# A graph-attention layer on eight cores: the first head's softmax ahead of the other heads, and adjacency and message weights laid out turned

### Which function is being tuned?

```python
# x [16, 512, 256] f32, adj [512, 512] int32 (about 1.6% ones), 4 heads of 256
def gat(x, adj, W, a):                       # W [H, F, O], a [H, 2 O]
    Wh = einsum('bnf,hfo->bhno', x, W)
    f1 = einsum('bhno,ho->bhn', Wh, a[:, :O]); f2 = einsum('bhno,ho->bhn', Wh, a[:, O:])
    e = f1[:, :, :, None] + f2[:, :, None, :]
    e = where(e > 0, e, 0.01 * e)
    attn = softmax(where(adj > 0, e, -1e9), axis=-1)
    return einsum('bhnm,bhmo->bhno', attn, Wh)
def layer0(h):
    h = concat_heads(elu(gat(h, adj, W_heads, a_heads)))   # 4 heads -> 1024 features
    o = elu(gat(h, adj, W_out, a_out))                     # one more attention unit
    return layernorm(relu(o @ w1 + b1) @ w2 + b2 + o) * gamma + beta
def layer1(h):                               # W [256, 512] = [Wi | Wj]
    return deg * (h @ Wi.T + b) + adj @ (h @ Wj.T)          # deg = row sums of adj
x = x + layer0(relu(layernorm(x)))
return x + layer1(relu(layernorm(x)))
```

### Which lines change?

The program gets the transposed adjacency as one more input and the message weights transposed, so that no transposes of them run on TensorE; `adjacency_hi`, `adjacency_lo`, `edge_sums` and the two transpose functions go, and GpSimd splits the turned adjacency and the message weights' low part from SBUF. Rows without edges are found from the masked maximum of the first head instead of from sums of the adjacency. The first head's attention vector is split by itself, and gets a row and a column of features of its own, ahead of those of all heads. The adjacency is loaded right after the first head's weights. The node shifts go from VectorE to GpSimd, and the call lists of all engines are put in another order.

```diff
@@ sync: loads
             for h in range(H):
-                sp.dma_start(heads_w[:, :, h, :], ...).then_inc(ld_head[h], 16)
-            for k in range(2):
-                sp.dma_start(adj_w[k].bitcast(I32), adj[cols(k, N // 2), :]...).then_inc(ld_adj[k], 16)
+                sp.dma_start(heads_w(h), ...).then_inc(ld_head[h], 16)
+                if h == 0:
+                    for k in range(2):
+                        sp.dma_start(adj_w[k].bitcast(I32), adj[cols(k, N // 2), :]...).then_inc(ld_adj[k], 16)
...
+            sp.wait_ge(hT_psum, KC)
+            sp.wait_ge(wp_lo, H)
+            sp.wait_ge(wa_made, 2 * (H - 1) * KC)
+            for k in range(2):
+                sp.dma_start(turned_w[k].bitcast(I32), adj_turned[cols(k, N // 2), :]...).then_inc(ld_turned[k], 16)
...
+            sp.wait_ge(adj_lo, NT // 2)
+            for k in range(KC):
+                sp.dma_start(msg_w[:, k, :]..., W_msg_turned...[k]).then_inc(ld_msg, 16)
+            sp.wait_ge(adj_lo, NT)
+            for part, w in zip(ffn_w, (w1, w2)):
+                sp.dma_start(part, ...).then_inc(ld_late, 16)
@@ TensorE
+            def first_row():
+                pe.wait_ge(first_wa_set, 1)
+                to = bank("featrow", 0, first_lo, 1)
+                for k in range(KC):
+                    pe.wait_ge(hT_lo, k + 1)
+                    last = split3(to[0:2, :], cut(Wa_first, ALL, k), cut(hT, ALL, k), k == 0, k == KC - 1)
+                last.then_inc(first_psum, 1)
+
+            def first_column():
+                pe.wait_ge(first_lo, 1)
+                pe.wait_ge(first_hi, 1)
+                to = bank("featcol", 0, first_col_copied, 1)
+                for t in range(NT):
+                    last = mm(to[:, cols(t, 2)], featrow[1][:, cols(t)], pick[:, 1:3], ...)
+                last.then_inc(first_col_psum, 1)
...
             spread_attention_vectors(0)
             spread_attention_vectors(1)
+            make_hT(0)
             spread_attention_vectors(2)
             spread_attention_vectors(3)
-            make_hT(0)
+            first_row()
             project(0, 0, 0)
+            spread(0)
+            first_column()
+            project(0, 0, 1)
+            project(0, 1, 0)
             feature_rows(0)
-            transpose_adjacency(0)
-            transpose_adjacency(1)
-            transpose_adjacency(2)
-            spread(0)
-            feature_columns(0)
-            spread(1)
-            project(0, 0, 1)
-            transpose_adjacency(3)
-            project(0, 1, 0)
-            project(0, 1, 1)
             transposes(0, 0)
+            project(0, 1, 1)
             transposes(0, 1)
+            spread(1)
+            spread(2)
+            feature_columns(0)
             attention(0, 0)
-            spread(2)
             make_hT(1)
...
             project(0, 3, 1)
+            out_project(0, 0)
             transposes(2, 0)
-            transpose_message_weights(0)
-            out_project(0, 0)
-            transpose_message_weights(1)
-            transposes(2, 1)
             project(1, 0, 0)
@@ ScalarE
             round_ident()
             weights_hi(0)
             normalise_nodes(0)
+            split_hT(0, 0)
+            split_hT(0, 1)
             weights_hi(1)
             weights_hi(2)
-            split_hT(0, 0)
-            split_hT(0, 1)
-            edge_sums(0)
-            edge_sums(1)
             weights_hi(3)
+            first_hi_row()
             values_hi(0, 0, 0)
-            adjacency_float(0)
-            adjacency_float(1)
-            feature_rows(0)
-            adjacency_hi(0)
-            adjacency_hi(1)
-            adjacency_hi(2)
-            feature_columns(0)
+            first_column()
             leaky(0, (0, 1))
...
@@ VectorE
+            def split_first_wa():
+                first = wa[:, :, 0:2 * H:H]
+                dve.wait_ge(first_wa_made, 2 * KC)
+                nc.vector.tensor_copy(Wa_first[0][:, :, :], first).then_inc(first_wa_step, 1)
+                dve.wait_ge(first_wa_step, 1)
+                tt(Wa_first[1][:, :, :], first, f32(Wa_first[0][:, :, :]), ALU.subtract).then_inc(first_wa_set, 1)
...
             split_avec()
             node_statistics(0)
             weigh(0)
-            node_shifts(0)
+            split_first_wa()
+            make_mask(0)
+            make_mask(1)
+            lo_hT(0, 0)
+            lo_hT(0, 1)
             weigh(1)
             weigh(2)
-            lo_hT(0, 0)
-            lo_hT(0, 1)
+            first_lo_row()
             weigh(3)
+            masked(0, 0)
+            rows_with_edges(0)
             split_wa()
-            make_mask(0)
-            make_mask(1)
-            rows_with_edges(0)
+            maximum(0, 0)
+            masked(0, 1)
             rows_with_edges(1)
             values_lo(0, 0, 0)
-            node_statistics(1)
-            feature_lo(0)
-            adjacency_lo(0)
-            masked(0, 0)
-            maximum(0, 0)
-            masked(0, 1)
-            values_lo(0, 0, 1)
-            adjacency_lo(1)
-            adjacency_lo(2)
             maximum(0, 1)
             inverse(0, 0)
-            masked(1, 0)
-            adjacency_lo(3)
+            node_statistics(1)
             normalise_rows(0, (0, 1))
             inverse(0, 1)
-            node_shifts(1)
             normalise_rows(0, (2, 3))
-            masked(1, 1)
+            values_lo(0, 0, 1)
+            feature_lo(0)
             prob_lo(0, 0)
             prob_lo(0, 1)
             values_lo(0, 1, 0)
             values_lo(0, 1, 1)
+            prob_lo(0, 2)
+            masked(1, 0)
+            masked(1, 1)
+            prob_lo(0, 3)
             maximum(1)
@@ GpSimd
+            def split_adjacency(jt):
+                pool.wait_ge(adj_float, jt // 2 + 1)
+                ts(adjT[0][:, jt, :], turned_w[jt // 2][:, jt % 2, :], 1.0, 1.0, ALU.mult, ALU.mult).then_inc(adj_hi, 1)
+                pool.wait_ge(adj_hi, jt + 1)
+                tt(adjT[1][:, jt, :], turned_w[jt // 2][:, jt % 2, :], f32(adjT[0][:, jt, :]), ALU.subtract).then_inc(adj_lo, 1)
```

More of the change, by code:

```diff
@@ L30 @@
 MASKED = -float(2 ** 100)
+EDGELESS = -float(2 ** 99)
 OUT = "out"
@@ L56, in bank_of, with gnn_kernel @@
     if step == "row" and n < 2:
-        return AC[n]
+        return (4, 7)[n]
+    if step == "featrow":
+        return (3, 6, 3)[n]
     if step in LATE_BANKS:
         return LATE_BANKS[step][n]
-    return {"featrow": 3, "featcol": 0, "row": 3, "feat": 0, "deg": 1}.get(step, GA[n % 2])
-def gnn_kernel(nc, x, adj, W_heads, a_heads, W_out, a_out, w1, b1, w2, b2, ln_gamma, ln_beta, W_msg, b_msg, out):
+    return {"featcol": 0, "row": 3, "feat": 0, "deg": 1}.get(step, GA[n % 2])
+def gnn_kernel(nc, x, adj, adj_turned, W_heads, a_heads, W_out, a_out, w1, b1, w2, b2, ln_gamma, ln_beta, W_msg_turned, b_msg, out):
     NB, N, F = x.shape
@@ L147, in gnn_kernel @@
         ld_head = [sem(f"ld_head{h}") for h in range(H)]
+        ld_turned, ld_bmsg = [sem(f"ld_turned{k}") for k in range(2)], sem("ld_bmsg")
         ld_avec, ld_msg, ld_const, ld_late = sem("ld_avec"), sem("ld_msg"), sem("ld_const"), sem("ld_late")
@@ L213, in psum, with heads_w @@
             return ps[bank_of(step, n)]
-        heads_w = flat(pp[0]).rearrange("p (k h o) -> p k h o", k=KC, h=H)
+        def heads_w(h):
+            return flat((y, yb)[h // 2])[:, cols(h % 2, KC * O)].rearrange("p (k o) -> p k o", k=KC)
         wout_w = flat(pp[2]).rearrange("p (k o) -> p k o", k=HC)
+        turned_w = [t.rearrange("p (t n) -> p t n", n=N) for t in (flat(xa), flat(y))]
         avec_f = flat(q)[0:2 * H, 0:O]
@@ L292, in _ @@
             sp.dma_start(xb[:, :, :], x[1].rearrange("(t p) f -> p t f", p=P)).then_inc(nodes_loaded, 16)
             sp.dma_start(wout_w, W_out.rearrange("(k p) o -> p k o", p=P)).then_inc(ld_wout, 16)
+            for dst, src in ((aout[:, :], a_out), (gamma[:, :], ln_gamma), (beta[:, :], ln_beta), (bias_f, b2)):
+                sp.dma_start(dst, src.partition_broadcast(dst.shape[0])).then_inc(ld_const, 16)
+            sp.dma_start(b1col[:, :], b1.rearrange("(k p) -> p k", p=P), allow_slow_non_contiguous=True).then_inc(ld_const, 16)
@@ L390, in spread @@
                     last.then_inc(unit_row, 1)
+                elif n == 0:
+                    pe.wait_ge(first_lo, 1)
+                    pe.wait_ge(first_hi, 1)
+                    mm(to[:, :], selector(2), featrow[1][:, :], start=True, stop=True).then_inc(unit_row, 1)
                 else:
@@ L525, in messages @@
             def messages(b, t):
+                if b == 0 and t == 0:
+                    pe.wait_ge(msgw_hi, KC)
+                    pe.wait_ge(msgw_lo, KC)
                 to = bank("lin", NT * b + t, own_added, NT * b + t + 1)
@@ L542, in gather @@
                     last.then_inc(sums_psum, 1)
[L544 to L550, removed]
             def degrees():
+                pe.wait_ge(adj_hi, NT)
+                pe.wait_ge(adj_lo, NT)
```

(177 more changed lines are left out.)

184 lines of the change are left out of this document (88 added, 96 removed).

### Where does the old version spend its time?

One profiled execution on the slowest core, in us unless ns is written; L12 is line 12 of the kernel. 1 busy time (PEld: TensorE's weight loads), 2 busy tenths in 40 slices (PEclk: granted clock), 3 DMA queues, 4 the chain that ended last, 5 costly groups with the idle time before them and its releaser, 6 DMA issues.

```text
span 205.6 us, 3685 instructions; the slowest of 8 cores (204.4 to 205.6 us)
## 1 busy us (share of the span) xinstructions
PE 186.6 (91%) x1240; PEld 169.0 (82%) x1240; DVE 150.8 (73%) x400; ACT 137.7 (67%) x287; POOL 90.3 (44%) x131
## 2 busy tenths in 40 slices
PE   0367848999999999999999999999999999999993
PEld 0244846879899898998989989899999997999793
DVE  4789999569887756677979576568672996897443
ACT  3298796948998996999769958560796447424300
POOL 6542608866522726489246552420652452032000
PEclk9999995899999999999999999999967999999999
DMA  4899620030000000000000000300000000000023
GB/s 128 247 274 229 143 105 5 0 102 2 3 0 0 5 0 2 3 0 0 0 0 3 0 0 5 104 0 3 0 0 0 3 0 0 3 0 2 5 91 113
DMA packets 7515, 8.12 MB, mean 39 GB/s; under 512 B 700, under 2 KB 6600, under 8 KB 7496
## 3 DMA queue, kind: packets, MB, share of 16 engines
q1 hardware_dynamic: 7496, 7.88, 14.0%
HBM read 6.83 MB, written 1.05 MB: 38 GB/s over the span
## 4 chain that ended last, share of the span: by engine, by line
PE 81%; DVE 11%; DMA 3%; ACT 2%; issue 1%; SPq 1%; DVEq 0%; ACTq 0%
PE bank L335 22%; PE bank L336 21%; PE bank L337 21%; PE bank L414 8%; DMA p<-L_gnn_W_heads 3%; DVE q L1135 2%; PE bank L558 2%; DVE adjT_lo L1278 1%; DVE mask L1321 1%; PE bank L423 1%; ACT xa L703 1%; PE bank L522 1%; PE bank L388 1%; PE bank L512 1%; DVE p L1167 1%
## 5 line engine op out<-in xcount | busy, mean ns | idle before, releaser
L1171 DVE TENSOR_TENSOR pT_lo<-bank,pT_hi 128x512 fp32r<-128x512 f32 x40 | 26.0, 681 | 8.8 <-ACT pT_hi L694 8.5
L1135 DVE CUSTOM_DVE_ANT_0 q<-mask,bank,some 128x512 f32<-128x512 bf16 x40 | 27.8, 742 | 6.3 <-PE bank L394 3.6
L763 ACT ACTIVATE p<-p,nm 128x512 f32<-128x512 f32 x40 | 28.4, 721 | 0.0
L694 ACT ACTIVATE pT_hi<-bank 128x512 fp32r<-128x512 f32 x40 | 22.1, 598 | 9.1 <-PE bank L414 8.0
L1553 POOL TENSOR_SCALAR yb<-yb 128x512 f32<-128x512 f32 x20 | 12.3, 626 | 33.1 <-ACT yb L787 33.1
L1558 POOL TENSOR_TENSOR h_lo<-yb,h_hi 128x512 fp32r<-128x512 f32 x14 | 17.9, 1294 | 19.1 <-ACT h_hi L694 19.1
L335 PE MATMUL bank<-pT_hi,Wh_hi 128*128 128x512 f32 x64 | 26.2, 410 | 0.0
L336 PE MATMUL bank<-pT_lo,Wh_hi 128*128 128x512 f32 x64 | 25.4, 397 | 0.0
L337 PE MATMUL bank<-pT_hi,Wh_lo 128*128 128x512 f32 x64 | 25.2, 394 | 0.0
L414 PE MATMUL bank<-ident,p 128*128 128x128 f32 x144 | 20.9, 290 | 3.0 <-DVE p L1167 2.3
L741 ACT ACTIVATE p<-q,f1col 128x512 f32<-128x512 f32 x32 | 21.0, 716 | 2.1 <-DVE g L1135 2.1
(11 more groups left out here) (203 smaller groups left out, 574.1 us busy)
## 6 DMA issues: line engine op xcount, KB each, us to landing
p<-L_gnn_W_heads SPq DMA_DIRECT2D x4, 256.0 KB, 7.0
p<-adj SPq DMA_DIRECT2D x2, 512.0 KB, 9.7
xb<-x SPq DMA_DIRECT2D x2, 512.0 KB, 7.5
p<-L_gnn_W_out SPq DMA_DIRECT2D x1, 1024.0 KB, 13.8
xa<-x SPq DMA_DIRECT2D x2, 256.0 KB, 3.4
y<-L_gnn_w SPq DMA_DIRECT2D x2, 256.0 KB, 11.1
xa<-L_gnn_W SPq DMA_DIRECT2D x1, 512.0 KB, 10.2
p<-x SPq DMA_DIRECT2D x1, 512.0 KB, 4.1
```

The lines of the kernel that those rows point to most:

```text
L694: return nc.scalar.activation(out_ap, in_ap, ACT.Copy)
L763: nc.scalar.activation(p[:, t, :], p[:, t, :], ACT.Exp, bias=nm[:, n % 2, t:t + 1], accum_out=rsum[:, t:t + 1]).then_inc(unit_exp, 1)
L1135: nc.vector.tensor_tensor_reduce(out=q[:, t, :], in0=mask[:, t, :], in1=psum("row", n)[:, :], scale=some[:, t:t + 1], scalar=-3e38, op0=AL ...
L1171: tt(pT[1][:, jt, :], psum(tr_step(n), jt)[:, :], f32(pT[0][:, jt, :]), ALU.subtract).then_inc(probs_lo, 1)
```

### What were the times without the change?

| | |
|---|---|
| time, median of 3 | 207.24 us (206.8 to 208.03) |
| the profiled execution | 207.44 us, span 205.6 us |
| TensorE busy | 186.6 us (91%) |
| VectorE busy | 150.8 us (73%) |
| ScalarE busy | 137.7 us (67%) |
| GpSimd busy | 90.3 us (44%) |
| chain that ended last | 81% TensorE, 11% VectorE |
| TensorE waits, longest | 4.8 us (attention vectors), 3.6 us (first nodes), 2.3 us (normalised probabilities) |

### What happened to the run time?

Run time went down by 1.5%.

The kernel after takes 204.63 us (median) beside 207.32 us of the kernel before: a ratio of 0.9854, 95% interval 0.9824 to 0.9883, so about 3.0 us less (2.4 to 3.6).

A forecast was written before the change was run, and what follows sets the result against it. The prediction took TensorE to bound the kernel except at the front, where VectorE decides. It summed 2.7 + 0.9 = 3.6 us, so 207.2 - 3.6 = 203.6 us, with 200.2 to 206.3 holding it 8 times in 10.

The forecast's parts named there:

- a gain of 2.7 us at the front: First attention product placed near 33.3 us against 36.01 us before, so the dense stretch starts 2.7 us earlier.
- 0.9 us for the message weights' transposes: In TensorE's dense stretch, eight transposes of the message weights go, at 0.44 us per four: 0.9 us gained.
- four low parts of the adjacency: At the front, low parts of the turned adjacency leave VectorE: 4 x 0.60 = 2.4 us.
- four masking passes of the second head: At the front, VectorE's passes move behind the first low part of the probabilities: 4 x 0.66 = 2.6 us.
- a projection of 2.6 us: On TensorE between the two groups of transposes; keeps part of VectorE's 5.0 us from being gained.
- the adjacency transposes: Twelve early transposes on TensorE, claimed to be about repaid by the new row and column products.
- room both ways: TensorE's clock could shift the time either way: eight transposes took 1.97 us in the slow stretch, four later 0.44 us.
- The strongest way to slower: TensorE arrives earlier, waits on ScalarE, falls to low clock several times more: 209.5 us; slower given 0.09.

### Why was the prediction right in its number and incomplete in its reason?

**The main cause.** The kernel is faster because the first head gets its features by itself, without waiting until the weights of all heads are folded, and so has its probabilities 4.7 us earlier (27.22 instead of 31.93 us, median of the cores). With that row and column taken out and all else left, the kernel took 207.99 us, and 208.03 us with the loads in the old order too: 3.3 to 3.6 us more than the kernel after and no better than the kernel before (207.44 us beside these runs). In both, the probabilities were ready when the kernel before had them (31.65 and 31.75 us). This shows that the gain hangs on the early head in the new order of the calls; both runs kept an order that was written for it, so the 3.3 to 3.6 us are not what it would bring to another order.

**The number.** The prediction said 203.6 us by a gain of 2.7 us at the front and 0.9 us for the message weights' transposes; measured were 204.63 us, a gain of 3.0 us (2.4 to 3.6). The first attention product began 2.84 us earlier (32.70 instead of 35.54 us). The message weights laid out turned in the kernel before, and nothing else, gave 206.45 us, 0.9 us less, and the lead came where the transposes had stood, in a stretch where TensorE never waited: leaving products out there was worth their time at full clock. That leaves about 2.1 us of time, give or take 0.8, for all the rest of the change, the early head included, where the prediction had 2.7.

**The step that failed: what the front's gain was made of.** The prediction counted 5.0 us of VectorE work taken off or put behind (four low parts of the adjacency, four masking passes of the second head) and cut it down to 2.7 for a projection of 2.6 us that now stands between the two groups of transposes; that projection ran at full clock and took 1.5 us (29.45 to 30.96 us on the slowest core). The new row and column it counted only as products that repay the adjacency transposes. That 2.7 came out near the 2.84 us is therefore in part luck. The runs weigh the steps otherwise:

- The early row and column, a cost in the sum, carry the gain: the kernel took 3.3 to 3.6 us more without them.
- The four low parts, 2.4 us of VectorE, came back as 1.95 us at the first attention product and as only 1.0 us of time (205.57 us with four subtractions of their size put back).
- The four masking passes, 2.6 us of VectorE, cost 5.2 us when they were put back ahead of the first low part (210.04 us). VectorE's low part came 3.4 us later, 0.7 us of it a wait for the row that they read, TensorE waited 2.1 us, and after that wait its clock was granted at the lower of its two levels while about ten of the first attention products ran (slowest core), 0.43 us each instead of 0.23.

The parts don't add up to the gain: 3.3 to 3.6, 1.0, 5.2 and, for the message weights, 0.9 us beside 3.0. They lie on one path: the early probabilities help only if their low part is made at once, and the masking put ahead of it brought a wait back and with it a stretch of low clock. That the masking order alone, without the early head, would have gained anything is not shown; the two runs without the early head had the new order and gained nothing.

**The clock.** The prediction left it as room both ways. In the profile before, TensorE waited 2.3 us for the probabilities from 28.5 us on, and the granted clock was 0.60 between 30 and 35 us and 0.72 up to 40, over the last transposes and the first attention products (0.43 us each). After, it waits 3.3 us from 19.7 us on, and the low clock (0.73, then 0.59) lies between 20 and 30 us, over a projection and the features of the other heads, which in six of the eight cores are finished within 0.3 us of the probabilities. In the other two, the slowest among them, the clock was lower for longer (0.59 between 25 and 30 us, elsewhere 0.75 to 1.00), TensorE came to the transposes 1.1 us behind the probabilities, and the first attention product began at 33.7 and 33.8 us where the others began at 32.5 to 33.4. The first twelve attention products and what follows them then run at full clock: the lead grows from 2.84 us at the first attention product to 3.98 us at the second graph's transposes (39.52 and 35.54 us), 0.23 us of it for a row that is now spread ahead. The Trainium skill, "TensorE: Matmul & The Clock Gate", Part 1, gives TensorE two levels, 1.2 and 2.4 GHz, by how busy it has been; the traces agree, with 0.43 and 0.23 us for the same product.

**What is lost again.** Of the 3.98 us some 0.7 go at once, so that the second head's attention has a lead of 3.29 us. On the slowest core TensorE waits 1.2 us for the low part of the second graph's nodes, which VectorE makes behind the masking of the second and the third head; on most cores this wait is at most 0.3 us, and the rest goes in other waits of that size.

**The strongest way to slower did not come.** It was that ScalarE, busy 9.90 of 10 us between 50 and 60 us, would hold TensorE up in the new order. ScalarE was busy for 9.66 us there, and TensorE for all 10.00. Though nearly full, it did not bind here, as its results were there when TensorE asked for them: the slowest core after has no TensorE wait above 0.3 us beyond 42 us.

**What busy shares say.** TensorE was busy for 91% of the span before and after. The Trainium skill, "Perfetto Trace Analysis", section "Identifying the Most-Contended Engine", warns that matmul busy time is a poor measure of how much is left; this case agrees, though not for the page's reason of pipelining: the share stayed while the time fell by 3.0 us, most of it from the front, where TensorE's rows look busy at the low clock too.

### What carries over to other kernels?

Where a kernel runs into one dense stretch, look for the first result that this stretch needs, and give it a small path of its own: here 2 rows of features ahead of 8 are extra work, and the kernel took 3.3 to 3.6 us more without them. Behind such a path, order the helper engine by who waits for it: here four passes of 2.6 us put too early cost their own time and then a stretch of low clock, 5.2 us together. A new operation in a change is not only a cost: ask what it lets start earlier before it goes into the sum.

### What did the runs show of the hardware that was not expected?

The same masking pass on VectorE took 0.682 us with a constant as its scale and 0.743 us with a scale of one value per partition (first head and other heads of the kernel after; 128 x 512). The subtraction that makes a 128 x 512 low part took 0.68 us on VectorE (the four put back) and 1.29 us on GpSimd (the adjacency's, kernel after), with both operands in SBUF.

The degree sums, 32 products of only 2 columns, are followed by a fall of the clock, in all eight cores before and in seven of eight after. From their start to the last output unit's attention took 11.9 us in some cores and 13.4 us in others of the same execution, in the kernel before (three at 11.9, five at 13.3 to 13.4) as in the kernel after (five at 11.5 to 12.0, three at 13.4). The granted clock tells them apart: from 148 to 158 us before it was 0.83 in the three and 0.66 in the five; from 144 to 156 us after, 0.72 in the three slow ones, 0.86 in four of the others and 1.00 in the one that took 11.5 us. That is 1.5 us of scatter, half of the measured gain, in a stage whose work on TensorE the change doesn't touch: so leads read there, or at the end of one span, are worth less than those read ahead of it.
